# Gate and up projections of a routed expert layer: one fp32 product, or three one-pass float32r products of a rounded part and a rest

### What does this kernel compute?

```python
x = x + layernorm(attn(layernorm(x)))        # 16 heads of 8, softmax over 256
y = layernorm(x)
dist = sqrt(max(d2(y, centroid), 1e-12))
w, sel = top_k(dist, 2); w = softmax(w)
for e in range(8):
    h = silu(y @ Wg[e] + bg[e]) * (y @ W1[e] + b1[e])
    out += we[:, e:e+1] * (h @ W2[e] + b2[e])
x = x + layernorm(out)
```

### What does the change do?

The gate and up weights and the transposed rows are each kept as two float32r tiles: the part that is rounded on being written, and the rest that a subtraction leaves. Each of the two fp32 products of a tile becomes three float32r products that add up in the same bank: rounded rows by rounded weights, rounded rows by the rest of the weights, and the rest of the rows by the rounded weights. GpSimd splits the weights (`split`, a copy and a subtraction for each of 16), one stage behind the folds, which are now at most three a stage; the first split waits for the bias rows. ScalarE writes the rounded rows, VectorE the rest of them (`rest_of_xtT`). Two buffers of the end are shared with others to make room.

```diff
--- before.py
+++ after.py
@@ -12,6 +12,7 @@
 def sandwich_layer(nc, x, w_qk, b_qk, w_v, b_v, w_o, b_o, cent, wg, bg, w1, b1, w2, b2, parts, head_rows,
                    ident_in, iota_in, out):
     fp32, bf16, u32, i32 = mybir.dt.float32, mybir.dt.bfloat16, mybir.dt.uint32, mybir.dt.int32
+    fp32r = mybir.dt.float32r
     ALU, ACT, AX = mybir.AluOpType, mybir.ActivationFunctionType, mybir.AxisListType
 
     NB, L, D = x.shape
@@ -33,7 +34,7 @@
     ROWS = DUMMY + 128
     ROW = D + 4
     NOWHERE = 2 * TOK
-    FILLS = 10
+    FILLS = 11
     KEEP = D - 1
     GROUP = 4
     NG = NT // GROUP
@@ -77,6 +78,7 @@
         before_i = sb("before_i", [128, 128], i32)
         w_drop = sb("w_drop", [128, 2, E, H])
         w_gu = sb("w_gu", [128, 2, E, H])
+        w_hi = sb("w_hi", [128, 2, E, H], fp32r)
         w2_sb = sb("w2_sb", [HP + 1, E, HC, D])
         root_pow = sb("root_pow", [128, 2 * NT])
         starts_b = sb("starts_b", [128, E], bf16)
@@ -149,7 +151,8 @@
         table_b = sb("table_b", [1, 2, TB], i32)
 
         xt = sb("xt", [128, XBUF, ROW])
-        xtT = sb("xtT", [128, 3, 128])
+        xtT_hi = sb("xtT_hi", [128, 3, 128], fp32r)
+        xtT_lo = sb("xtT_lo", [128, 3, 128], fp32r)
         silu = sb("silu", [128, 2, H])
         h_sb = sb("h_sb", [128, 2, H])
         hT = sb("hT", [HP + 1, 2, HC, 128])
@@ -166,12 +169,12 @@
         w_top = sb("w_top", [128, 2, NT])
         y_in = sb("y_in", [128, 2, NT, D])
         y_mix = sb("y_mix", [128, NT, D])
-        moe = sb("moe", [128, NT, D])
+        moe = y_mix
         moe_n = sb("moe_n", [128, NT, D])
         shift_a = sb("shift_a", [128, NT])
         shift_m = sb("shift_m", [128, NT])
         shift = sb("shift", [128, NT])
-        out_sb = sb("out_sb", [128, NT, D])
+        out_sb = moe_n
 
         xs = nc.dram_tensor("xs", [ROWS, ROW], fp32)
         ys = nc.dram_tensor("ys", [2 * TOK, D], fp32)
@@ -184,7 +187,7 @@
 
         def bank_xtT(i):
 
-            return bank_a if i < 2 else psum[:, 4, :]
+            return bank_a[:, 128 * i:] if i < 2 else psum[:, 4, :]
 
         def pair_banks(n):
 
@@ -262,6 +265,9 @@
         xt_in = [sem(f"xt_in{i}") for i in range(XBUF)]
         xtT_ps = sem("xtT_ps")
         xtT_ready = sem("xtT_ready")
+        xtT_lo_ready = sem("xtT_lo_ready")
+        w_hi_done = sem("w_hi_done")
+        w_lo_done = sem("w_lo_done")
         gu_ps = sem("gu_ps")
         silu_done = sem("silu_done")
         h_ready = sem("h_ready")
@@ -443,18 +449,21 @@
 
             def transpose_xt(i):
                 pe.wait_ge(xt_in[i % XBUF], 16 * (i // XBUF + 1))
-                need(pe, xtT_ready, i)
+                need(pe, xtT_lo_ready, 0 if i < 2 else i)
                 if i == 0:
                     pe.wait_ge(opt_ready, NB - 1)
                 nc.tensor.transpose(bank_xtT(i)[:, 0:128], xt[:, i % XBUF, 0:D], ident[:, :])\
                     .then_inc(xtT_ps, 1)
 
             def gate_up(i, e):
-                pe.wait_ge(xtT_ready, i + 1)
+                pe.wait_ge(xtT_lo_ready, i + 1)
                 need(pe, h_ready, i - 1)
                 for m in range(2):
-                    last = nc.tensor.matmul(bank_gu(i, m), xtT[:, i % 3, :], w_gu[:, m, bass.ds(e, 1), :],
-                                            start=True, stop=True)
+                    nc.tensor.matmul(bank_gu(i, m), xtT_hi[:, i % 3, :], w_hi[:, m, bass.ds(e, 1), :], start=True, stop=False)
+                    nc.tensor.matmul(bank_gu(i, m), xtT_hi[:, i % 3, :], w_drop[:, m, bass.ds(e, 1), :].bitcast(fp32r), start=False,
+                                     stop=False)
+                    last = nc.tensor.matmul(bank_gu(i, m), xtT_lo[:, i % 3, :], w_hi[:, m, bass.ds(e, 1), :],
+                                            start=False, stop=True)
                 last.then_inc(gu_ps, 1)
 
             def transpose_h(i):
@@ -502,7 +511,7 @@
                     if s >= 1:
                         positions(s - 1)
                     if s == NB - 1:
-                        pe.wait_ge(xtT_ready, 2)
+                        pe.wait_ge(xtT_lo_ready, 2)
                         project_v(s)
 
             pe.wait_ge(drop_done, 1)
@@ -530,8 +539,7 @@
                 for p in range(PAIRS):
                     slot(s, p)
 
-            pe.wait_ge(folded, NF)
-            pe.wait_ge(gu_bias_here, NF * 16)
+            pe.wait_ge(w_lo_done, NF)
             pe.wait_ge(w2_here, 2 * 16)
             pe.wait_ge(table_a_ready, 1)
             experts = {}
@@ -612,9 +620,9 @@
                 nc.scalar.activation(x2T[0:KEEP, :], bank_b[0:KEEP, 0:L], ACT.Copy).then_inc(x2T_ready, 1)
 
             def evacuate_xtT(i):
-                act.wait_ge(xtT_ps, i + 1)
+                act.wait_ge(xtT_ps, max(i + 1, 2))
                 need(act, gu_ps, i - 2)
-                nc.scalar.activation(xtT[0:KEEP, i % 3, :], bank_xtT(i)[0:KEEP, 0:128], ACT.Copy).then_inc(xtT_ready, 1)
+                nc.scalar.activation(xtT_hi[0:KEEP, i % 3, :], bank_xtT(i)[0:KEEP, 0:128], ACT.Copy).then_inc(xtT_ready, 1)
 
             def gate_silu(i):
                 act.wait_ge(gu_ps, i + 1)
@@ -903,6 +911,12 @@
                 nc.vector.tensor_tensor(h_sb[:, i % 2, :], psum[:, 2 * (i % 2) + 1, 0:H], silu[:, i % 2, :], ALU.mult)\
                     .then_inc(h_ready, 1)
 
+            def rest_of_xtT(i):
+                dve.wait_ge(xtT_ready, max(i + 1, 2))
+                need(dve, gu_ps, i - 2)
+                nc.vector.tensor_tensor(xtT_lo[0:KEEP, i % 3, :], bank_xtT(i)[0:KEEP, 0:128],
+                                        xtT_hi[0:KEEP, i % 3, :].bitcast(fp32), ALU.subtract).then_inc(xtT_lo_ready, 1)
+
             def evacuate_hT(i):
                 dve.wait_ge(hT_ps, i + 1)
                 need(dve, y_ps, i - 1)
@@ -937,6 +951,9 @@
                     first_table()
                 if p == 5 and s == NB - 1:
                     second_table_base()
+                if p == 7 and s == NB - 1:
+                    rest_of_xtT(0)
+                    rest_of_xtT(1)
 
             input_stats(0)
             dve.wait_ge(ident_here, 16)
@@ -980,6 +997,8 @@
             for i in range(TILES + 1):
                 if i < TILES:
                     hidden(i)
+                if i + 2 < TILES:
+                    rest_of_xtT(i + 2)
                 if i >= 1:
                     evacuate_hT(i - 1)
                 if i == 1:
@@ -1107,10 +1126,12 @@
                     send_rows(s - 1)
                 for f in range(folds_to(s - 1), folds_to(s)):
                     fold(f)
+                for f in range(folds_to(s - 2), folds_to(s - 1)):
+                    split(f)
 
             def folds_to(s):
 
-                return 0 if s < 0 else min(6 + 2 * s, NF)
+                return 0 if s < 0 else min(3 + 3 * s, NF)
 
             def fold(f):
                 if f == 0:
@@ -1118,6 +1139,16 @@
                     pool.wait_ge(drop_here, 2 * 16)
                 nc.gpsimd.tensor_tensor(w_gu[0:KEEP, f % 2, f // 2, :], w_gu[0:KEEP, f % 2, f // 2, :],
                                         w_drop[0:KEEP, f % 2, f // 2, :], ALU.subtract).then_inc(folded, 1)
+
+            def split(f):
+
+                if f == 0:
+                    pool.wait_ge(gu_bias_here, NF * 16)
+                pool.wait_ge(folded, f + 1)
+                w, hi, lo = w_gu[:, f % 2, f // 2, :], w_hi[:, f % 2, f // 2, :], w_drop[:, f % 2, f // 2, :].bitcast(fp32r)
+                nc.gpsimd.tensor_copy(hi, w).then_inc(w_hi_done, 1)
+                pool.wait_ge(w_hi_done, f + 1)
+                nc.gpsimd.tensor_tensor(lo, w, hi.bitcast(fp32), ALU.subtract).then_inc(w_lo_done, 1)
 
             def send_y(i):
                 pool.wait_ge(y_ready, i + 1)
@@ -1133,7 +1164,8 @@
             nc.gpsimd.memset(x2T[:, :], 1.0).then_inc(fills, 1)
             nc.gpsimd.memset(xnT[:, :, :], 1.0).then_inc(fills, 1)
             nc.gpsimd.memset(ones_b[:, :], 1.0).then_inc(fills, 1)
-            nc.gpsimd.memset(xtT[:, :, :], 1.0).then_inc(fills, 1)
+            nc.gpsimd.memset(xtT_hi[:, :, :].bitcast(fp32), 1.0).then_inc(fills, 1)
+            nc.gpsimd.memset(xtT_lo[:, :, :].bitcast(fp32), 0.0).then_inc(fills, 1)
             nc.gpsimd.iota(before_i[:, :], [[1, 128]], base=0, channel_multiplier=-1).then_inc(pool_iota, 1)
             ln_root("in", 1)
             nc.gpsimd.iota(ids[:, :, :], [[128, NT], [TOK, 2]], base=0, channel_multiplier=1).then_inc(pool_iota, 1)
```

### What did one profiled run look like?

How to read it: one execution, slowest core, us unless ns; L and a number is a source line. 1 busy time by engine, 2 the same in 40 slices (tenths; PEclk the granted TensorE clock), 3 DMA queues, 4 the chain that set the end, 5 groups by cost and what they waited for, 6 DMA issues and landing times.

```text
span 336.6 us, 5547 instructions
## 1 busy us (share of the span) xinstructions
PE 229.0 (68%) x1454; PEld 166.8 (50%) x1454; DVE 185.3 (55%) x626; ACT 192.6 (57%) x730; POOL 132.3 (39%) x163
## 2 busy tenths in 40 slices
PE   2696675836765866659767799949998999991000
PEld 1464343524543545346544568728776777770000
DVE  4265596546595766966659737452433343440770
ACT  1399698648697886977956834212333333332571
POOL 3225122163651634517132145272385433442262
PEclk9996596765677765858655569996999999998555
DMA  4999999742320000000000200111112121102622
GB/s 134 269 357 303 274 275 276 171 134 2 35 2 4 29 2 24 10 2 32 0 19 24 59 33 16 50 62 52 49 34 68 38 61 42 55 19 78 174 63 62
DMA packets 47926, 28.55 MB, mean 85 GB/s; under 512 B 8653, under 2 KB 46728, under 8 KB 47896
## 3 DMA queue, kind: packets, MB, share of 16 engines
q1 hardware_dynamic: 45334, 23.93, 29.4%
q0 software_dynamic: 2272, 4.27, 3.9%
q10 hardware_dynamic: 290, 0.00, 0.0%
HBM read 13.61 MB, written 15.03 MB: 85 GB/s over the span
## 4 chain that ended last, share of the span: by engine, by line
PE 37%; DMA 20%; DVE 13%; ACT 13%; SPq 5%; issue 5%; POOL 3%; POOLq 0%
DMA xs<-pad_rows 14%; PE psum L456 12%; ACT psum L600 9%; PE psum L395 7%; PE psum L473 6%; DVE neg_max L745 5%; PE psum L464 3%; DMA ys<-y_rows,xt 3%; SPq L309 2%; DMA xt<-xs 2%; PE psum L360 2%; DMA y_in<-ys 2%; PE psum L380 2%; PE psum L422 2%; PE psum L449 1%
## 5 line engine op out<-in xcount | busy, mean ns | idle before, releaser
L600 ACT ACTIVATE psum<-psum,neg_max 128x256 f32<-128x256 f32 x256 | 116.2, 472 | 31.4 <-DVE neg_max L745 31.3
L745 DVE TENSOR_REDUCE neg_max<-psum 128x2 f32<-128x512 f32 x128 | 80.6, 682 | 46.5 <-PE psum L395 46.3
L395 PE MATMUL psum<-k_all,q_head 32*128 32x256 f32 x512 | 73.1, 573 | 17.6 <-ACT psum L600 16.0
L395 PEld LDWEIGHTS psum<-k_all,q_head 32*128 32x128 f32 x512 | 45.0, 270 | 36.5 <-ACT psum L600 25.2
L456 PE MATMUL psum<-w_gu,xtT 128*128 x156 | 55.9, 483 | 5.1 <-DVE h_sb L903 3.7
L1080 POOL DMA_INDIRECT xs<-rows,pos_u x32 | 32.1, 1005 | 69.1 <-DVE pos_u L819 48.9
L600 ACT ACTIVATION_READ_ACCUMULATOR psum<-psum,neg_max 128x1 f32 x256 | 59.3, 232 | 0.0
L1124 POOL DMA_INDIRECT ys<-y_rows,xt x39 | 38.0, 975 | 45.6 <-ACT y_rows L627 39.4
L903 DVE TENSOR_TENSOR h_sb<-psum,silu 128x342 f32<-128x342 f32 x39 | 20.1, 514 | 55.6 <-ACT silu L622 55.6
L622 ACT ACTIVATE silu<-psum 128x342 f32<-128x342 f32 x39 | 17.8, 457 | 46.7 <-PE psum L456 45.9
L456 PEld LDWEIGHTS psum<-w_gu,xtT 128*128 128x128 f32 x156 | 28.1, 200 | 15.5 <-issue 8.4
(11 more groups left out here) (160 smaller groups left out, 290.7 us busy)
## 6 DMA issues: line engine op xcount, KB each, us to landing
xs<-pad_rows SPq DMA_DIRECT2D x1, 9042.0 KB, 46.3
xt<-xs SPq DMA_DIRECT2D x39, 66.0 KB, 1.8
y_in<-ys SPq DMA_DIRECT2D x8, 256.0 KB, 5.0
w_gu<-in_wg SPq DMA_DIRECT2D x1, 1368.0 KB, 7.2
w_gu<-in_w SPq DMA_DIRECT2D x1, 1368.0 KB, 10.5
w_drop<-in_wg SPq DMA_DIRECT2D x1, 1368.0 KB, 14.0
w_drop<-in_w SPq DMA_DIRECT2D x1, 1368.0 KB, 15.6
w_sb<-in_w SPq DMA_DIRECT2D x1, 1368.0 KB
```

The costliest lines, as they stand in the source:

```text
L395: last = nc.tensor.matmul(pair_banks(n)[:, i, half * L:(half + 1) * L], q_head[group, s % 2, 2 * jp + half, t * 128:(t + 1) * 128], k_all[ ...
L600: last = nc.scalar.activation(scores, scores, ACT.Exp, bias=neg_max[:, s % 2, 2 * p + i, half:half + 1], accum_out=row_sum[:, s % 2, at:at ...
L745: nc.vector.tensor_reduce(neg_max[:, s % 2, 2 * p + i, :], pair_banks(n)[:, i, :].rearrange("p (h m) -> p h m", h=2), AX.X, ALU.max, negat ...
```

### How fast was the old version?

| | |
|---|---|
| time, median of 3 runs | 340.28 us (338.87 to 340.58) |
| the profiled execution's own time | 338.38 us |
| its span | 336.6 us |
| mean granted TensorE clock | 0.765 of full speed |
| TensorE (PE) busy | 229.0 us, 68% |
| VectorE (DVE) busy | 185.3 us, 55% |
| ScalarE (ACT) busy | 192.6 us, 57% |
| GpSimd (POOL) busy | 132.3 us, 39% |
| gate and up MATMULs (L456) | 156 records, 55.9 us |

### What was predicted before the run?

The prediction took TensorE to set the pace in the tiles and GpSimd's in-order work to delay the attention stages: 340.3 + 32 (block 1's root) + 13 (next four stages) - 11 (tiles) = 374 us, range 362 to 386.

### Faster or slower?

The edit cost 13.2% of the run time.

With the change the kernel took 385.72 us (median of 4 runs, 382.33 to 387.14) against 340.43 us (4 runs, 338.87 to 341.95): 1.132 times the time before, 95% interval 1.122 to 1.141. The forecast was 374 us with a range of 362 to 386, so the median lies 0.3 us inside its upper end, and two of the four executions (386.93 and 387.14) lie above it. The profiled execution took 382.33 us with a span of 380.5 us, 43.9 us more than the span before.

What follows compares the result with a forecast made beforehand.

Steps and rivals of the forecast that it cites:

- The wait for block 1's root: Attention, GpSimd: the first split waits for bias rows, moving the root from 72.3 to about 104 us, about +32 us.
- the three splits: GpSimd ahead of block 1's root: three copies of about 0.5 us and subtractions of about 0.9, 4.4 us in all.
- The landing: Last bias row, after SyncE's issuing ends at 97.6 us: some 2 us to land, there at about 99.6.
- The next four stages: Attention after block 1's root: GpSimd's added folds and splits cost 3 us and a little more each, +13 us.
- The tiles: Gate and up products on TensorE: six at half a record take 0.87 us instead of 1.16; 39 tiles give back about 11 us.
- the new subtraction of rows: VectorE in the tiles: it should fit beside the shorter tile; no cost was counted.

### Why was the prediction right, and where it was not?

**Main cause.** The change lost its time on GpSimd, not on TensorE. GpSimd works its program in order, and the first weight split, which needs the bias rows, stood ahead of a reciprocal root that VectorE already waited for. VectorE's row maxima stand behind that root, and the softmax behind them. In the profile after, GpSimd idles 26.1 us for the last bias row and VectorE waits 38.2 us for the root. With that wait alone taken out (a kernel that leaves out the gate and up biases), the kernel took 360.1 us instead of 385.7. With the folds and splits moved to where GpSimd idles anyway, and nothing left out, it took 340.8 us, the time of before (340.4). So the loss of 45 us is 26 us of waiting and 19 us of in-order work ahead of the roots, net of what the tiles gained. The profiles of these two kernels bear out the 19: the root of block 5 stands at 181.2 us in the first and at 162.4 us in the second.

**The wait for block 1's root: forecast 32 us, measured 33.8.** The mechanism held: the last bias row was issued at 96.2 us, and the three splits took 4.2 us (4.4 forecast). The landing was mis-sized: GpSimd went on 5.6 us after the start of the issue, where 1.3 us of issuing and 2 us had been counted, 2.2 us too little. A third fold (0.9 us) and a later start of the sending (68.0 instead of 65.5 us) cost nothing here, because the wait for the bias rows hid them.

**The next four stages: forecast 13 us, measured 14.1.** The forecast counted three folds and three splits (7.1 us) in place of two folds (1.8 us), ahead of a root with 1.0 us of slack. These terms give 4.3 us a stage, 17 us in four; the "3 us and a little more" that was counted instead has no reason beside it, so that the 13 us came so near is in part luck. Three folds and three splits took 6.8 us, and the roots slipped by 4.0, 3.7, 3.5 and 2.9 us. The first is 6.8 less 1.8 less 1.0. The later stages of the kernel after stayed at 25.4 us while those of before had been longer than the first (21.7 and 21.9 against 21.4 us), and the last had only one fold.

**The tiles: forecast 11 us gained, measured 3.7, and this is the step that failed.** It said that a one-pass product takes half an fp32 record and that 39 tiles give back six times the difference. Two things were wrong in it.

- The size of the product. The float32r products follow each other by 0.157 us, not 0.145, so a tile without stalls gains 0.21 us (its period is 2.05 instead of 2.26 us) and not 0.29: 8 us in all. The Trainium skill ("FP8 and Floating Point Precision", section TensorE Precision Notes) says that true fp32 takes four passes of the array. The Trainium skill's page "TensorE: Matmul & The Clock Gate" (section Step-by-step: what each phase is for) has a stream of products cost as many cycles as it has columns, which makes 142 ns here as an estimate. For fp32 the traces agree: four records, two products, take 1.16 us for 342 columns at the full granted clock, and a product's 0.58 us is about four times 142 ns. The float32r products took 157 ns, so there the measurement decides.
- The assumption that each tile is bound by TensorE's array. Every fourth tile loads four expert numbers into registers of TensorE. Its period was 3.0 us with fp32 products and 3.25 us with float32r ones, so the tile that holds the loads got longer while its three neighbours got shorter: four tiles gained 0.45 us together, where four times 0.21 is 0.84. With the loads taken out of the loop, which multiplies later tiles with the weights of the first four tiles' experts, the long tiles are gone in both kernels, and from the first tile to the last the float32r kernel needs 95.0 us against 101.6, a gain of 6.6; with the loads it was 101.5 against 105.2 in the kernels as they stood. Why the loads cost more with more instructions in a tile was not tested, and the 1.4 us between 6.6 and 8 were not traced.

That the new subtraction of rows would fit beside the shorter tile held: without the loads the float32r tiles follow each other by 2.05 us with the subtraction in place.

A further 1.3 to 1.4 us are lost between the root of block 6 and the first tile: 12.25 us in two float32r profiles, 10.98 and 10.83 in the fp32 ones. The forecast had no such term. 0.9 us of it is a wait of the value projection for VectorE's two new subtractions of rows; the rest was not traced.

**What stays open.** With GpSimd's work in the gaps and the loads in place, the float32r kernel took 340.8 us and the fp32 kernel of the same form 338.1. The two profiled executions, 2.9 us apart, show where: the first tile starts 2.4 us later in the float32r kernel, and from the first tile to the last it takes 104.4 us against 103.8, so that the gain of 3.7 us of the other pair is absent. The float32r kernel's executions scatter between 338.0 and 343.8 us. In its profiled one a tile after 1.90 us of waiting for rows ran its products at 0.29 us each, twice the usual. The clock was granted there at the lower of its two levels, 1.2 GHz (0.50 of full in the stretch from 264 to 266 us), and the tile took 3.6 us. A fp32 kernel is not free of this: in the profile of before the tile that starts at 229.4 us, after a tile of 7.6 us in which TensorE waited 4.0 us for rows, had 0.53 of the full clock and took 4.17 us, where the same tile took 2.73 us in the fp32 kernel with its folds in the gaps. Whether such dips are commoner with float32r products, and how much of the scatter they make, was not settled.

```profile
262.79 0.64 PE L462 MATMUL psum<-w_hi,xtT_hi 128*128 x1
263.21 0.49 PE L463 MATMUL psum<-w_drop,xtT_hi 128*128 x1
263.50 0.49 PE L465 MATMUL psum<-w_hi,xtT_lo 128*128 x1
```

Open too is whether the wait could be had away at its source. The bias rows were late because SyncE issued them behind the second weights, from 75.7 us on; no run issued them sooner.

**The verdict.** Slower was forecast at 0.94 and came with 13%. The total of 374 us was 12 us low: 7.3 us of the tile gain did not come, the first wait was 1.8 us longer, the four stages 1.1 and the way to the first tile 1.3 us. The rest lies between the profiled execution, 43.9 us above that of before, and the medians, 45.3 us apart. That the time still fell into the range, 0.3 us under its upper end, is luck: the mechanism of the loss was right, the gain that was set against it was not.

### What carries over to other kernels?

Before work is added to an engine that looks half idle, ask what its program has behind the new place, and when the slowest input of the new work is there: here GpSimd was idle for 61% of the time, and the added work still cost 45 us in one place and nothing measurable in another, ahead of the sending of rows and, for the splits, from stage 3 on, when the bias rows were there. A saving inside a loop counts only in those rounds that the saved engine really bounds; the periods of several successive rounds, not the duration of one, show how many those are. Work out the waits first, and look at what stands in order behind each.

### What did the runs show of the hardware that was not expected?

- float32r products of 342 columns and a 128-column stationary tile follow each other by 0.157 us at the full clock and by 0.28 to 0.29 us at the lower one; fp32 records of the same shape by 0.29 us at the full clock.
- On GpSimd a copy of 128x342 from fp32 to float32r took 0.47 us and a subtraction 0.91 us, whether 127 or 128 partitions were used.
- Loading four expert numbers into TensorE's registers made a tile 0.75 us longer with fp32 products (3.0 against 2.26 us) and 1.2 us longer with float32r ones (3.25 against 2.05 us).
- Sixteen loads of one bias row each, permuted element by element, kept SyncE issuing for 25 us before (72.1 to 97.6 us) and for 22 us after (75.7 to 97.5 us), and in the profile after, GpSimd's wait for the last of them ended 5.6 us after its issue began.
- The load of the second weights, issued behind the 9 MB clear of the row table, kept SyncE issuing for 39.9 us in the profile after, and the 4 KB load behind it for 14.1 us. The clear itself landed 46 to 50 us after its issue in the seven profiles.
